# Attention pipeline: the first turn of queries moved ahead of the last contexts, and the next slot's first scores directly behind them

### Which function is being tuned?

```python
h = concatenate([patches(x) @ W_tok, txt], axis=1)          # 64 sequences of 25 + 77 = 102 tokens, 256 wide
h = h + attention(layernorm(h))
h = h + experts(layernorm(h))                               # 8 experts, 2 per token, 1024 wide inside

def attention(x):                                           # 16 heads of 16
    n = layernorm(x)
    q, k, v = l2norm(heads(n @ Wq)), l2norm(heads(n @ Wk)), heads(x @ Wv)
    resonance = sigmoid((q @ k.T - THRESH) * SHARP)
    modulation = resonance * (q @ gq)[:, None] * (k @ gk)[None, :]
    return merge(modulation @ v) @ Wo + bo
```

### Which lines change?

TensorE: the first turn of a pair (`turn(a, 0)` at the head of slot s) is issued in the slot before, as `turn(p, 0)` between the last value projection and the last contexts. The first scores move ahead of `project_qk(0)`, so they stand directly behind these contexts. ScalarE: the copy of that turn moves from the head of the slot, behind `keep_gates`, to the end of the slot before, behind `keep_v(1)` and ahead of `keep_gates`. VectorE's program stays as it is. The number of instructions is the same.

```diff
--- before.py
+++ after.py
@@ -626,9 +626,9 @@
                 p, a, o, r = s - PROJ, s - ATT, s - OUT, s - ROUTE
                 has_p, has_a, has_o, has_r = ok(PROJ, SLOTS), ok(ATT, SLOTS), ok(OUT, SLOTS), ok(ROUTE, SLOTS)
 
-                def turn(b):
-
-                    n = 2 * a + b
+                def turn(pair, b):
+
+                    n = 2 * pair + b
                     pe.wait_ge(q["qn_ready"], n + 1)
                     if late(n, 1):
                         pe.wait_ge(q["qkT_ready"], n)
@@ -691,11 +691,9 @@
                     product(bV[0:N, 0:D + 2 * HEADS], p % 2, b, m.w_hi, m.w_lo, slice(2 * D, QKV)).then_inc(q["v_done"], 1)
 
                 if has_a:
-                    turn(0)
+                    scores(a, 0, 0)
                 if has_p:
                     project_qk(0)
-                if has_a:
-                    scores(a, 0, 0)
                 if ok(1, SLOTS):
                     pe.wait_ge(q["x1_ready"], s)
                     if ok(ROUTE + 1, SLOTS):
@@ -724,7 +722,7 @@
                 if has_p:
                     project_qk(1)
                 if has_a:
-                    turn(1)
+                    turn(a, 1)
                     collapse(a, 0)
                     scores(a, 1, 0)
                 if has_r:
@@ -744,6 +742,8 @@
                     mm.then_inc(q["lg_done"], 1)
                 if has_p:
                     project_v(1)
+                if has_p:
+                    turn(p, 0)
                 if has_a:
                     collapse(a, 1)
 
@@ -755,8 +755,8 @@
                 p, a, o = s - PROJ, s - ATT, s - OUT
                 has_p, has_a, has_o = ok(PROJ, SLOTS), ok(ATT, SLOTS), ok(OUT, SLOTS)
 
-                def keep_turned(b):
-                    n = 2 * a + b
+                def keep_turned(pair, b):
+                    n = 2 * pair + b
                     act.wait_ge(q["qkT_done"], n + 1)
                     if late(n, 2):
                         act.wait_ge(q["score_done"], 4 * n - 4)
@@ -820,8 +820,6 @@
 
                 if has_o:
                     keep_gates(o, 1)
-                if has_a:
-                    keep_turned(0)
                 if ok(1, SLOTS):
                     keep_x1(0)
                     keep_x1(1)
@@ -845,7 +843,7 @@
                 if has_p:
                     squares_of(1)
                 if has_a:
-                    keep_turned(1)
+                    keep_turned(a, 1)
                     keep_gates(a, 0)
                     resonance(a, 1, 0)
                 if ok(ROUTE, SLOTS):
@@ -860,6 +858,7 @@
                     resonance(a, 1, 1)
                 if has_p:
                     keep_v(1)
+                    keep_turned(p, 0)
                 if s in choose_in:
                     first, n = choose_in[s]
                     cols = cols_of(first, n)
```

### Where does the old version spend its time?

The page is one execution under the profiler, slowest core; times in us unless marked ns, Lnnn a source line. Parts: engine busy times, 40 slices in busy tenths (PEclk is TensorE's granted clock), DMA queues, the critical chain, the costliest instruction groups (busy, mean ns, idle before and its releaser), DMA issues.

```text
span 1263.1 us, 37912 instructions
## 1 busy us (share of the span) xinstructions
PE 1167.5 (92%) x12272; PEld 964.8 (76%) x12273; DVE 868.8 (69%) x2987; ACT 610.1 (48%) x1255; POOL 437.0 (35%) x354
## 2 busy tenths in 40 slices
PE   7479999999999999993399999999999999999886
PEld 5357777777777777772288888888888888888764
DVE  6768888888888888877355566665566665556553
ACT  4257777777777777751133333333333333333332
POOL 0000005050505050626344544454444454444332
PEclk9679999999999999995599999999999999999998
DMA  8312334333434333211123323323332323322221
GB/s 278 124 40 81 89 89 90 89 91 90 91 93 90 96 89 94 50 43 23 52 44 51 46 43 49 50 46 50 46 46 46 50 47 49 49 43 46 43 33 25
DMA packets 78793, 84.65 MB, mean 67 GB/s; under 512 B 25856, under 2 KB 68928, under 8 KB 78560
## 3 DMA queue, kind: packets, MB, share of 16 engines
q1 hardware_dynamic: 51856, 52.83, 15.4%
q0 software_dynamic: 25024, 28.79, 14.9%
q10 hardware_dynamic: 1808, 1.64, 0.4%
HBM read 52.76 MB, written 30.37 MB: 66 GB/s over the span
## 4 chain that ended last, share of the span: by engine, by line
PE 41%; issue 3%; DMA 3%; DVE 2%; POOL 1%; ACT 1%; POOLq 0%; ACTq 0%; DVEq 0%
PE bY L1258 21%; PE bH L1275 19%; PE bX L1242 2%; DMA out_rows<-y,to_id 2%; DMA x<-xln_rows,from_id 1%; DVE act_hi L1345 1%; DVE y L1357 1%; ACT act_f L1298 1%; DVE act_lo L1346 1%; POOL out_rows L1207 0%; POOL x L1216 0%; POOLq L1131 0%; DVE xT L1339 0%; ACTq L1298 0%; ACT xT L1292 0%
## 5 line engine op out<-in xcount | busy, mean ns | idle before, releaser
L1298 ACT ACTIVATE act_f<-bH,b 128x256 f32<-128x256 f32 (+1 forms) x472 | 190.5, 454 | 393.5 <-PE bH L1275 382.9
L1275 PE MATMUL bH<-xT,w_ffn_hi 128*128 128x256 bf16 (+1 forms) x1888 | 301.1, 266 | 6.2 <-issue 4.3
L885 POOL DMA_INDIRECT table_rows<-entry,slot_i x128 | 146.4, 1144 | 419.3 <-DVE entry L962 210.1
L1207 POOL DMA_INDIRECT out_rows<-y,to_id x109 | 180.5, 1656 | 291.6 <-DVE y L1357 124.9
L1275 PE MATMUL bH<-xT,w_ffn_lo 128*128 128x256 bf16 (+1 forms) x944 | 249.4, 266 | 0.0
L1258 PE MATMUL bY<-w_ffn_hi,act_hi 128*128 x872 | 238.7, 274 | 3.8 <-DVE act_lo L1346 2.6
L1258 PE MATMUL bY<-w_ffn_hi,act_lo 128*128 x872 | 238.3, 273 | 0.0
L1258 PE MATMUL bY<-w_ffn_lo,act_hi 128*128 x872 | 238.3, 273 | 0.0
L1345 DVE CAST act_hi<-act_f 128x512 bf16<-128x512 f32 (+1 forms) x236 | 95.4, 404 | 188.2 <-ACT act_f L1298 187.9
L1275 PEld LDWEIGHTS bH<-xT,w_ffn_hi 128*128 x1888 | 175.1, 98 | 34.4 <-issue 8.9
L1346 DVE TENSOR_TENSOR act_lo<-act_f,act_hi 128x512 bf16<-128x512 f32 (+1 forms) x236 | 153.8, 652 | 8.1
(11 more groups left out here) (212 smaller groups left out, 2000.9 us busy)
## 6 DMA issues: line engine op xcount, KB each, us to landing
w_stage<-in_w_ffn SPq DMA_DIRECT2D x32, 512.0 KB, 7.1
out_rows<-h SPq DMA_DIRECT2D x32, 204.0 KB
xln_rows<-x SPq DMA_DIRECT2D x32, 204.0 KB
h<-in_txt SPq DMA_DIRECT2D x32, 154.0 KB
h_again<-in_txt SPq DMA_DIRECT2D x32, 154.0 KB
pat<-in_patches SPq DMA_DIRECT2D x12, 384.0 KB, 5.4
table_rows<-entry,slot_i POOLq DMA_INDIRECT x128, 2.7
x<-xln_rows,from_id POOLq DMA_INDIRECT x109, 2.8
```

Of the source, the lines that this page charges most:

```text
L885: nc.gpsimd.indirect_dma_start(dram["table"], bass.IndirectOffsetOnAxis(ap=slot_i[0:N, b, i:i + 1], axis=0), entry[0:N, b, i, :], None).th ...
L1207: nc.gpsimd.indirect_dma_start(dram["out"], bass.IndirectOffsetOnAxis(ap=to_id[:, k % 2, h:h + 1], axis=0), y[:, k % 2, h], None, compute_ ...
L1275: mm = nc.tensor.matmul(bH[b][:, f * TILE:f * TILE + P * row_parts(u)], lhs, xT[:, at, p, kc, 0:P * row_parts(u)], start=i == 0, stop=i == ...
L1298: ins = nc.scalar.activation(act_f[:, 2 * b + f, cols], bH[b][:, f * TILE:f * TILE + P * row_parts(u)], ACT.Gelu, bias=m.b1[:, bass.ds(e * ...
```

### What were the times without the change?

| | |
|---|---|
| median of 3 runs | 1264.31 us (1262.98 to 1264.96) |
| the profiled execution | 1264.94 us, span 1263.1 us |
| granted TensorE clock, mean | 0.959 |
| busy share of the span | PE 92%, DVE 69%, ACT 48%, POOL 35% |
| attention stage, 410.5 us from 126.3 to 536.8 | PE 410.50 us busy, DVE 351.90, ACT 300.63 |

### Did it help?

Change in run time: +1.6%.

| | before | after |
|---|---|---|
| median of 6 runs | 1264.63 us (1262.98 to 1266.79) | 1284.18 us (1276.90 to 1293.58) |
| ratio | | 1.0156, 95% interval 1.0116 to 1.0195 |
| profiled execution: time, span, mean granted clock | 1264.94, 1263.1, 0.959 | 1276.90, 1275.1, 0.963 |
| the other five: mean granted clock | | 0.947 (1293.58 us) to 0.958 (1283.63 us) |
| 130 to 540 us: PE busy of 410 us | 410.00 | 398.59 |

The kernel became 1.6% slower, and its executions, which lay within 4 us, now lie within 17. The profiled one is the fastest of the six.

The account below looks back on a forecast made before the run. The prediction took TensorE to bound the attention stage. Late queries in choosing (6.2 us), placing (8.8) and ordinary slots (1.1), less 1.0 already waited, gave about +15 us; less 0.5, it stated 1278.5 us, range 1270 to 1284.

Parts of the forecast that it names:

- +15 less 0.5: Whole kernel: about +15 us of TensorE idle time, 0.5 taken off for the ramp and the smaller last groups.
- TensorE bounds the stage and the change takes no work off it: Attention stage, 32 pairs: TensorE busy 9 tenths or more; the change only demands the first normalised queries and keys earlier.
- The queries are late by 0.77 us in choosing and 1.25 us in placing slots: First turn: VectorE delivers after the contexts' former start, by 0.77 us when choosing experts, 1.25 when placing tokens.
- Eight choosing and seven placing slots, some +15 us: Attention stage: 6.2 us in choosing, 8.8 in placing, 1.1 in ordinary slots, less 1.0 already waited.
- The ordinary slots, forecast at +1.1: Some ten ordinary attention slots: queries 0.11 us late in each, 1.1 us together.
- Nothing wins the idle time back: Attention stage: TensorE's idle time stays lost, since VectorE's next slot hangs on the contexts' end, which shifts along.
- The copy of the turned queries fits beside the contexts: ScalarE's copies fit beside the contexts (1.36 us), so the scores start without a wait.
- the sum was made at full clock: Attention stage: the sum of about +15 us counts only slots times lateness, with no term for a lower clock.

### Why the prediction missed: the waits were seen, the clock behind them was left out

The main cause of the slowdown: the first transposes of the normalised queries ("the first turn") were moved ahead of the last contexts, and VectorE delivers these queries too late for that in nearly every slot in which it also chooses experts or places tokens. TensorE, which was busy for 410.00 of 410 us in the attention stage, now stops there: choosing slots went from 15.96 to 16.69 us and placing slots from 15.46 to 16.68. On top of it TensorE's clock falls to 1.2 GHz behind some of these stops. With the new order in ordinary slots alone, the kernel took 1265.1 us against 1264.3: the order by itself costs nothing there.

The predicted time was 1278.5 us (1270 to 1284), the measured one 1284.18, just outside; four later runs of the same kernel had a median of 1280.73, inside. (The prediction's own terms, +15 less 0.5, give 1278.9 us and not 1278.5, which changes nothing.) Point by point:

- **TensorE bounds the stage and the change takes no work off it: right.** The order saves a little, 0.14 us in an ordinary slot (15.31 for 15.45 us). It isn't kept in all of them, and doesn't show in the time.
- **The queries are late by 0.77 us in choosing and 1.25 us in placing slots: right.** The slots grew by 0.73 and 1.22 us.
- **Eight choosing and seven placing slots, some +15 us: too many.** Six of each showed the full wait, a seventh choosing slot 0.66 us and a seventh placing slot 0.16. That makes 6 x 0.73 + 0.66 + 6 x 1.22 + 0.16 = 12.5 us. The eighth choosing slot is the one in the next point. The ordinary slots, forecast at +1.1, came out at -0.4.
- **Nothing wins the idle time back: wrong by 2.4 us.** The last period of the stage, from one second turn of a pair to the next, fell from 14.86 to 12.42 us. There nothing is projected any more, and before the change the scores waited 0.92 us for the copy of the turned queries, with a stretch of lower clock behind it in which the output product took 3.52 us. The earlier turn takes that wait away and the product takes 1.89 us. So some 0.9 us of this is a wait and 1.6 the clock.
- **The copy of the turned queries fits beside the contexts: right.** The scores behind the contexts start without a new wait, and ordinary slots are as short as before to within 0.2 us.
- **The step that failed: the sum was made at full clock.** Idle time was priced at its own length, though even the kernel before had one stop with a stretch of lower clock behind it. In the profiled execution after the change two placing slots ran at the lower clock and took 19.86 and 18.30 us for 16.68, 4.8 us together; in a second profile three did, 6.4 us. With the move in placing slots alone five did, and the kernel took 1291.3 us; when each gap was filled with idle matmuls that nobody reads, the clock stayed at 1.00 and the same kernel took 1273.7 us. With the same filling in the whole change no such slot was left either, and it took 1278.4 us.

How much of the 19.6 us between the medians is the clock is known only roughly. The profile of the comparison, at +12.0 us the fastest of the six runs, balances: 12.5 us of waits and 4.8 of clock, less 0.4 and 2.4 won, are +14.5 over the slots from the sixth to the last; the expert stage has -1.9 and the remainder -0.6. By medians, an estimate: the filled kernel, less the 1.2 us that its filling costs in a slot without a wait, is 13 us above the kernel before. That leaves some 7 of the 19.6 us to the clock, and 3 of the 16.4 us of the four later runs. But the interval of the filled kernel reaches from 11 to 20 us above, and the second profile has 6.4 us of clock where this estimate gives 3.

That the predicted number came near was in part luck. At full clock the slots lost 11.2 us (12.5 less 0.4 and 0.9), not 14.6; the clock, left out, added 3.2 (4.8 less 1.6) in the profile.

On the clock, these traces show a granted clock of 0.50 behind stops of TensorE and 1.00 again later, and two placing slots hit in one profile of a kernel, three in the next. The Trainium skill ("TensorE: Matmul & The Clock Gate", Part 1, The HAM clock gate) states that the chip halves TensorE's clock when it finds the engine idle and restores it after activity, and that the point at which it changes varies from one run to the next. The traces agree on both, though only some stops were followed by the lower clock, one in 18 of those of 0.65 us and ten in 18 of those of 1.15 us, counted over two profiles of the whole change and one each of its choosing and its placing slots alone.

What stays open: which wait brings the clock down. With the move in placing slots alone, where TensorE ran without a stop between them, five of six waits of 1.15 us did so, and each cost 4.7 us. With the whole change, where a wait of 0.65 us comes one slot ahead of each, it was two or three of six, and they cost 1.6 to 3.2 us. With the move in choosing slots alone one of six waits of 0.65 us did. No run was made that varies the spacing of the waits. The clock of the executions of 1283.6 us and more was seen only as its mean (0.947 to 0.958), since the profiled one was the fastest; that their longer time is the clock in this stage is inferred from the other profiles.

### What carries over to other kernels?

Before an operation is moved ahead on the engine that sets the pace, set the end of what feeds it beside the start of what it is to overtake, in every kind of slot and not only in the ordinary one. Here the queries came 0.1 us late in the ordinary slots, and 0.7 and 1.2 us late in the slots with extra work on the feeding engine. Where a TensorE that was fully busy gets gaps, count the stretch at half clock behind them as well, and give the range that width upwards; a control that fills the gap with idle matmuls tells the two costs apart.

### What did the runs show of the hardware?

- Behind some stops of 0.65 to 1.15 us in a stream of matmuls the granted clock fell from 1.00 to 0.50: behind one of six stops of 0.65 us with the change in choosing slots alone, two or three of six of 1.15 us with the whole change, five of six with the change in placing slots alone. Behind the stop that ended at 197.84 us it was low for some 7 us in which TensorE was busy throughout (0.79, 0.50 and 0.85 in the three windows from 196 to 208 us), and the slot lost 3.2 us. In the worst case it was low for some 10 us, and the slot lost 4.7 us.
- Fewer waits can cost more. With the seven placing slots changed the kernel took 1291.3 us, with all 32 changed 1280.7 us on the same chip.
- Eight idle matmuls of 102 x 102 (16 in the trace, 1.6 us) in place of each wait in the placing slots brought the kernel with these slots alone changed from 1291.3 to 1273.7 us, at the price of 0.07 us in a slot with a wait and 1.3 us in one without.
